# Scores of the first item behind tiles 12 to 15, with two expert products ahead of them; the product of state and decayed queries ahead of the first transposes

**Trace summary.** The page is one execution under the profiler, slowest core; times in us unless marked ns, Lnnn a source line. Parts: engine busy times, 40 slices in busy tenths (PEclk is TensorE's granted clock), DMA queues, the critical chain, the costliest instruction groups (busy, mean ns, idle before and its releaser), DMA issues.

```text
span 89.5 us, 2060 instructions; the slowest of 8 cores (86.7 to 89.5 us)
## 1 busy us (share of the span) xinstructions
PE 80.1 (89%) x606; PEld 70.2 (78%) x606; DVE 52.4 (59%) x183; ACT 31.8 (35%) x67; POOL 15.4 (17%) x38
## 2 busy tenths in 40 slices
PE   2999989999996089999999698999999999999980
PEld 2999865689994069988998586786998979899970
DVE  3988856978455041195579745877478441522790
ACT  2952379892252002052201122678222202417000
POOL 6977000000000000000000600536300004150000
PEclk9999999999999855699999999999999999999999
DMA  0989999242576907400000000000000000000012
GB/s 5 277 136 318 262 358 349 95 164 81 207 130 158 314 32 181 158 0 0 0 4 0 0 7 0 0 0 0 0 0 11 0 0 0 0 11 0 0 41 77
DMA packets 4538, 7.55 MB, mean 84 GB/s; under 512 B 560, under 2 KB 2736, under 8 KB 4400
## 3 DMA queue, kind: packets, MB, share of 16 engines
q1 hardware_dynamic: 4384, 7.34, 28.0%
q10 hardware_dynamic: 144, 0.09, 0.7%
HBM read 5.59 MB, written 1.84 MB: 83 GB/s over the span
## 4 chain that ended last, share of the span: by engine, by line
PE 65%; SPq 9%; DVE 7%; issue 7%; DMA 5%; ACT 3%; DVEq 0%; ACTq 0%
PE down L471 11%; PE down L469 11%; PE up L599 7%; PE up L441 6%; DMA kstack<-query_key_parts 5%; PE up L443 5%; PE up L442 5%; PE score L543 4%; SPq L358 4%; SPq L365 3%; PE yy L556 3%; DVE total L793 2%; SPq L373 2%; PE up L457 2%; PE up L463 2%
## 5 line engine op out<-in xcount | busy, mean ns | idle before, releaser
L662 ACT ACTIVATE hf<-up 128x512 f32<-128x512 f32 x32 | 19.0, 600 | 35.8 <-PE up L443 33.0
L471 PE MATMUL down<-w2nat,hf 128*128 128x128 f32 x112 | 22.6, 285 | 0.0
L469 PE MATMUL down<-w2nat,hf 128*128 128x128 f32 x112 | 22.6, 285 | 0.0
L469 PEld LDWEIGHTS down<-w2nat,hf 128*128 128x128 f32 x112 | 19.0, 201 | 1.2
L471 PEld LDWEIGHTS down<-w2nat,hf 128*128 128x128 f32 x112 | 18.0, 202 | 0.0
L793 DVE SCALAR_TENSOR_TENSOR z_more<-down,combine_tok,z_more 128x128 f32<-128x128 f32 x28 | 8.0, 345 | 10.6 <-PE down L471 10.6
L793 DVE SCALAR_TENSOR_TENSOR total<-down,combine_tok,total 128x128 f32<-128x128 f32 x28 | 8.1, 344 | 9.8 <-PE down L471 9.5
L441 PE MATMUL up<-zhi,w1hi 128*128 128x512 f32 x28 | 13.2, 471 | 0.3
L915 DVE TENSOR_TENSOR A<-score,decay_sb 128x512 f32<-128x512 f32 x16 | 10.2, 681 | 3.6 <-PE score L543 3.6
L443 PE MATMUL up<-zlo,w1hi 128*128 128x512 f32 x28 | 11.3, 402 | 0.0
L442 PE MATMUL up<-zhi,w1lo 128*128 128x512 f32 x28 | 11.2, 402 | 0.0
(11 more groups left out here) (141 smaller groups left out, 104.2 us busy)
## 6 DMA issues: line engine op xcount, KB each, us to landing
query_key_parts<-parts SPq DMA_DIRECT2D x12, 128.0 KB, 3.1
w1nat<-w SPq DMA_DIRECT2D x4, 256.0 KB, 5.8
w2nat<-w SPq DMA_DIRECT2D x4, 256.0 KB, 7.8
decay_sb<-decay SPq DMA_DIRECT2D x1, 1024.0 KB, 10.2
qblk<-query_key_parts SPq DMA_DIRECT2D x8, 96.0 KB
kstack<-query_key_parts SPq DMA_DIRECT2D x2, 384.0 KB
xin<-x SPq DMA_DIRECT2D x1, 256.0 KB, 3.5
wproj<-w_proj SPq DMA_DIRECT2D x1, 256.0 KB, 6.5
```

The costliest lines, as they stand in the source:

```text
L469: pe.matmul(o[:, toks], hf[:, FC * e, toks], w2nat[:, FC * e, :], start=True, stop=False, skip_group_check=True)
L471: return pe.matmul(o[:, toks], hf[:, FC * e + 1, toks], w2nat[:, FC * e + 1, :], start=False, stop=True, skip_group_check=True)
L662: act.activation(hf[:, k, :], up[n % 2][:, :], ACT.Silu).then_inc(s_h, 1)
```

**Old kernel.**

- time, median of 3 runs: 91.72 us (90.88 to 91.74)
- the profiled execution's own time: 91.0 us
- span of its slowest core (core 5): 89.5 us, mean granted TensorE clock 0.962
- spans of the eight cores: 86.7 to 89.5 us, clocks 0.962 to 1.000
- TensorE matmul busy: 80.1 us, 89% of the span
- VectorE busy: 52.4 us, 59%
- ScalarE busy: 31.8 us, 35%
- GpSimd busy: 15.4 us, 17%

**Computes.**

```
x  = layernorm(x)                                  # (16, 256, 128)
# retention: 16 heads of 8 features
q, k, v = x @ W_q.T, x @ W_k.T, x @ W_v.T
attn = einsum('bihd,bjhd->bhij', q, k) * decay / sqrt(8)    # decay[h,i,j] = gamma_h ** (i-j), 0 for j > i
y    = einsum('bhij,bjhd->bihd', attn, v)
y    = group_norm_per_batch_item_and_head(y) * gn_weight + gn_bias
ret  = y @ W_o.T
# feed-forward: 8 experts of 256 hidden features, two rounds
for _ in range(2):
    zn = rmsnorm(z) * norm_w                       # z starts as the layernormed x
    combine = weights of the chosen experts (two of four groups, one expert in each)
    h = silu(zn @ w1[e].T);  y_e = h @ w2[e].T
    z = z + sum_e combine[:, e] * y_e
out = x_in + ret + z
```

**Change tried.** Two tables and the place of one product change; no arithmetic does. The down products of experts 3 and 5 are issued one step earlier (10 and 14 instead of 11 and 15). The score tiles of the first item, in pairs at steps 10, 12, 14 and 15 before, stand in pairs at steps 12, 13, 14 and 15. The product of state and decayed queries, which starts the sum of the second value tile, is a function of its own, and in the first round it is issued ahead of the transposes `norm_transpose(1, 0)` instead of behind them.

```diff
@@ PE_AT
     "state": ((0, 6), (0, 7)),
-    "down": ((0, 6), (0, 7), (0, 9), (0, 11), (0, 13), (0, 15),
+    "down": ((0, 6), (0, 7), (0, 9), (0, 10), (0, 13), (0, 14),
              (1, 7), (1, 8), (1, 10), (1, 11), (1, 13), (1, 15)),
-    "score": ((0, 10), (0, 10), (0, 12), (0, 12), (0, 14), (0, 14), (0, 15), (0, 15),
+    "score": ((0, 12), (0, 12), (0, 13), (0, 13), (0, 14), (0, 14), (0, 15), (0, 15),
               (0, K + 1), (0, K + 1), (1, 4), (1, 4), (1, 7), (1, 7), (1, 8), (1, 8)),
@@ tensor engine
+            def ret_earlier(b):
+
+                pe.matmul(yy[:, P:2 * P], state[:, b, :], q1[:, b, :], start=True, stop=False, skip_group_check=True)
+
             def ret_av(b, t):
                 if t == 0:
                     pe.wait_ge(s_state_sb, BC)
                     wait(pe, s_yn, b)
                 pe.wait_ge(s_A, b * TB * G + TB * (G - 1) + t + 1)
-                o = yy[:, t * P:(t + 1) * P]
-                if t > 0:
-                    pe.matmul(o, state[:, b, :], q1[:, b, :], start=True, stop=False, skip_group_check=True)
                 for h in range(GH):
...
                 for n in due(PE_AT["values"], (r, s)):
+                    if n % TB > 0:
+                        ret_earlier(n // TB)
                     ret_av(*divmod(n, TB))
...
                 if r == 0:
                     ret_av(0, 0)
+                    ret_earlier(0)
                     norm_transpose(1, 0)
                     ret_av(0, 1)
```

**Outcome.** The edit saved 5.1% of the run time.

The changed kernel took 86.81 us (median of 4 runs, 86.39 to 87.01), the kernel before 91.67 us in as many runs of the same comparison (90.88 to 91.74). The ratio is 0.9486, 95% interval 0.9409 to 0.9563: faster, by 4.9 us. Forecast were 86.6 us in 85.5 to 88.4. In some executions the cores of one die take longer whatever the kernel is; the ratios leave such runs out, the medians and ranges beside them do not.

What follows compares the result with a forecast made beforehand. TensorE was taken to bound the kernel almost everywhere except at the wait for the stacked keys. Sum: -3.3 - 2.8 + 0.7 - 0.3 = -5.7 us on the profiled core, 5.1 us expected: 86.6 us, range 85.5 to 88.4.

Steps and rivals of the forecast that it cites:

- an allowance made for another reason: Whole kernel: cores with a shorter low-clock stretch gain less and may be last, so 5.1 us expected instead of 5.7 us.
- The gap is filled: Before the first item's first score product: 3.26 us of moved down and up products fills TensorE's 3.27 us wait, -3.3 us.
- The clock stays up: In the 5.8 us behind the wait for the stacked keys: clock no longer at 0.51, -2.8 us.
- The crowded scores cost 0.7 us net: First item's score tiles in four neighbouring steps: tiles 6 and 7 wait about 1.5 us for banks, +0.7 us net.
- the refund: At the round's end: part of the 1.5 us bank wait returns, as VectorE already lags TensorE by about as much.
- The product of state and decayed queries gains 0.3 us: Moved into TensorE's 0.74 us wait for the normalised tiles: second value product ends 0.3 us earlier on the next round's path.

**Why the prediction was right, and where two of its terms were off.**

The time before was 91.67 us beside the changed kernel's 86.81 us; 86.6 us were forecast. The direction, the mechanism and the size held; two small terms did not, and an allowance made for another reason hid that.

**Main cause, shown.** The first score product of the first item waited 3.27 us for the stacked queries and keys, and TensorE, which works in program order, could do nothing meanwhile; behind that it ran 5.8 us at a granted clock of 0.51, the 1.2 GHz level. Two costs of about equal weight went away with one reordering. In the kernel before with the wait filled by 20 matmuls of zeros, the first score tile started no earlier (31.40 us on average over the cores, for 31.37 us), the clock stayed at full speed on all cores (0.997 to 1.000), and the kernel took 89.69 us against 92.38 us on the same chip, ratio 0.974 (0.967 to 0.981): about half of the gain of 5.1% is the clock alone. The other half is the useful work in the gap, less what the crowded scores cost. The Trainium skill, "TensorE: Matmul & The Clock Gate", section "The HAM clock gate", says that the array's clock is throttled by default and released by activity, and that the gate's ratio is either half or full. The trace of the kernel before agrees on the two levels: in slices of half a microsecond from 30.5 to 38 us all eight cores show 0.50 or 1.00, and other values only in the slice in which the level changes.

**The gap is filled: right.** The prediction set one down product (1.70 us) and two up products (0.78 us each) against a wait of 3.27 us. In the trace after the change they run from 28.31 us to about 31.5 us and the first score tile starts at 31.62 us, 31.66 before. The transfers did not move, as it had assumed. The margin was nil, though: in the profiles of three variants of the changed kernel (the two down products put back, the state product put back, two more score banks) the keys landed later on some cores, which then waited up to 1.16 us for them, with the clock at 1.00.

**The clock stays up: right.** 2.8 us were put down for it. The same stretch shows 1.00 after the change; in the profile before, the core that kept 1.00 got from its first score tile to its first transposes in 16.66 us and the profiled core in 19.33 us, 2.7 us more; and the filled wait alone gave 2.4 us of 91.67 (1.7 to 3.0). The whole kernel gets less than the profiled core because that core's low-clock stretch was among the longest: clocks of 0.962 to 1.000 before became 0.997 to 1.000, and the spans, 86.7 to 89.5 us before, 84.0 to 85.3 us.

**The crowded scores cost 0.7 us net: right in kind, too small.** The prediction saw that TensorE would wait about 1.5 us for score banks, and the trace shows 1.08 us plus a stretched last pair. The step that failed is the refund: it held that VectorE's lag at the round's end would give about half back, 0.8 us. Between the start of the first value product and that of the normalised tile, VectorE's tail shrank only from 1.39 us (49.17 to 50.56) to 1.00 us (44.69 to 45.69), 0.4 us, so about 1.1 us were given back. The two rows of core 5 before the change:

```profile
49.17 1.08 PE L556 MATMUL yy<-A,vpad 128*32 128x128 f32 x32
...
50.56 0.48 DVE L776 TENSOR_SCALAR zn<-z_more,rstd 128x128 f32<-128x128 f32 x2
```

With tiles 6 and 7 in two idle banks and nothing else changed, the stretch from VectorE's first masking (its multiplication of a score tile with the decay mask, which frees the bank) to the normalised tile was 1.15 us shorter and the ratio 0.938 instead of 0.949: nearly all that was given back. With the two moved down products back at their old steps the wait only moved from tile 6 to tile 4 (0.88 us there) and the stretch was 0.5 us longer: the crowd comes from where the scores stand, and moving the down products ahead made it cheaper, by letting VectorE end sooner behind the first value product (1.00 us for 1.39). A masking takes 681 ns on average before the change, and a score tile waits for its bank behind the weightings and maskings that stand ahead in VectorE's queue. The Trainium skill, "VectorE: DVE Perf Modes", section "The TRN2 errata", gives 691 ns for a float32 `tensor_tensor` addition of 512 elements, and the trace agrees within 2%.

**The product of state and decayed queries gains 0.3 us: wrong in size.** It does run in the wait for the normalised tiles (45.70 us, transposes at 46.12) and delays nothing. But 5.57 us from the first transpose to the next round's first full-width up product became only 5.51 us, and with the product put back behind the transposes it was 5.57 us again: 0.06 us, and 0.03 us on average over the eight cores. The step that failed took the end of the second value product for the path. Behind it stand the low part of the input and the second item's transposes, which wait for VectorE and ScalarE. The timed ratio, 0.950 (0.943 to 0.957), is too coarse to show it.

**The sum.** Predicted on the profiled core -5.7 us, measured -5.0 us (89.5 to 84.5). The difference is the two mis-sized terms, 0.4 and 0.24 us, and 0.1 us of the clock. The 5.1 us expected for the kernel took 0.6 us off for cores that gain less, and that allowance, made for another reason, is what brought the forecast so close to 4.9 us; this is partly luck. Its right size the runs do not fix: by the slowest spans of the two profiles (89.5 and 85.3 us) it is 0.8 us, by the times 0.1 us.

What stays open: how much of the second half of the gain is idle time alone was not measured by a run, only read from the timeline; and the 1.1% by which the changed kernel's ratio differs from that of the kernel with the down products put back, and from that of the kernel with two more score banks, come with overlapping intervals, so both sizes rest on the traces.

**What to carry to other kernels.**

A wait of an in-order TensorE has two prices: its length, and what the clock does behind it. Look at the granted clock of the stretch after a wait before costing it, and test the two apart with matmuls that compute nothing. Work put into the gap has to come from behind it, and what it was spaced with crowds together there: count the consumer's work for each pair of banks (here two maskings and four weightings, 2.4 us, against one up product of 0.7 us and a pair of score products of 0.5 us) to see where the next wait appears. Time gained at one product is only worth what the next join leaves of it.

**What the runs showed of the hardware.**

Idle time did not always bring the lower clock. Behind the matmuls of zeros put into the wait, core 7 had TensorE busy for 4.57 of 5.80 us at a clock of 1.00, and in the changed kernel 1.20 us without a matmul in 6.50 us left it at 1.00; in the profile before the change core 7 had waited 2.3 us for the keys and kept 1.00, while cores 1, 5 and 6, after 3.26, 3.27 and 2.76 us, ran at 0.50 in 31.7 to 35.0 us, and cores 0, 2, 3 and 4, after 2.68 to 3.21 us, at 0.57 to 0.68. The length of the wait does not order them, and the difference between cores of one execution is not explained by these runs.

The fall can come after the wait. On cores 1, 5 and 6 the clock fell while TensorE was idle; on cores 0, 2, 3 and 4 it stood at 1.00 up to 32.0 us or later, although their first score tiles had started at 30.81 to 31.63 us and TensorE was busy from there on, and fell to 0.50 only then. Such a late fall cost less: from the first score tile to the first transposes these four cores took 18.25 us, cores 1, 5 and 6 19.21 to 19.50 us, and core 7 16.66 us.

The landing of the stacked keys varies as well. On core 5 the sync engine issued their read at 26.44 us in the profile before the change and at 26.53, 26.68, 26.67, 27.10 and 25.44 us in the five others (the changed kernel, the down products put back, two more banks, the state product put back, the filled wait), and the first score tile started at 31.66, 31.62, 31.94, 32.36, 32.60 and 30.38 us, although no edit touched the transfers.
